# Feature tiles between adjacency turns, a different order of slot sums, and type one-hots made once

**Profile.** The page is one execution under the profiler, slowest core; times in us unless marked ns, Lnnn a source line. Parts: engine busy times, 40 slices in busy tenths (PEclk is TensorE's granted clock), DMA queues, the critical chain, the costliest instruction groups (busy, mean ns, idle before and its releaser), DMA issues.

```text
span 6643.0 us, 80210 instructions
## 1 busy us (share of the span) xinstructions
PE 4141.7 (62%) x24589; PEld 2808.9 (42%) x24589; DVE 5348.2 (81%) x7868; ACT 1875.4 (28%) x3874; POOL 2826.2 (43%) x2522
## 2 busy tenths in 40 slices
PE   3522223225776777777777755568888888655554
PEld 1422222223334333333333322257877787544443
DVE  7566666674333999999999989989995999599999
ACT  1166666783111222222222221211111111111111
POOL 3777777600002555555555455546553666000000
PEclk6555555557885877877887766689997999555555
DMA  1111111010000111111111111122221222133332
GB/s 37 39 33 35 35 24 30 20 54 2 1 1 14 44 44 44 41 44 44 41 43 44 42 27 26 28 86 83 84 84 48 84 83 90 64 111 111 112 111 73
DMA packets 192174, 342.46 MB, mean 52 GB/s; under 512 B 71414, under 2 KB 116106, under 8 KB 191267
## 3 DMA queue, kind: packets, MB, share of 16 engines
q1 hardware_dynamic: 130067, 315.83, 14.2%
q0 software_dynamic: 61712, 21.50, 2.6%
HBM read 267.74 MB, written 75.91 MB: 52 GB/s over the span
## 4 chain that ended last, share of the span: by engine, by line
DVE 45%; PE 28%; issue 18%; ACT 4%; POOL 4%; DVEq 1%; DMA 1%; SPq 0%; POOLq 0%; ACTq 0%
PE ps L898 8%; DVE arena L1572 7%; PE ps L838 4%; PE ps L1033 3%; DVE arena L1698 3%; DVE arena L1836 3%; PE ps L985 3%; POOL arena L683 2%; DVE arena L1911 2%; DVE arena L1866 2%; DVE arena L1905 2%; DVE arena L1720 2%; DVE arena L1709 2%; DVE arena L1727 2%; PE ps L772 2%
## 5 line engine op out<-in xcount | busy, mean ns | idle before, releaser
L638 POOL DMA_INDIRECT arena<-h_tab,arena x808 | 886.8, 1097 | 1602.2 <-DMA h_tab<-nodes 805.2
L628 POOL DMA_INDIRECT sorted_d<-arena x808 | 852.1, 1055 | 303.1 <-issue 256.5
L898 PE MATMUL ps<-arena,ident 128*128 128x512 f32 x1616 | 894.4, 704 | 40.8 <-DVE arena L1727 40.8
L1033 PE MATMUL ps<-arena 128*128 128x128 f32 x6000 | 822.2, 297 | 56.1 <-DVE arena L1866 51.1
L1033 PEld LDWEIGHTS ps<-arena 128*128 128x128 f32 x6000 | 765.8, 208 | 71.0 <-issue 65.9
L1006 PE MATMUL ps<-arena 128*128 x6000 | 548.1, 205 | 291.4 <-issue 276.6
L1698 DVE TENSOR_TENSOR arena<-ps,arena 128x1024 f32<-128x1024 f32 (+1 forms) x504 | 577.2, 1187 | 144.6 <-PE ps L879 130.8
L1572 DVE TENSOR_TENSOR arena<-arena,ps 128x128 f32 x1500 | 428.9, 286 | 257.1 <-PE ps L810 102.6
L810 PE MATMUL ps<-arena 128*128 128x128 bf16 x1500 | 226.4, 306 | 648.9 <-DVE arena L1551 568.1
L681 POOL TENSOR_TENSOR arena<-arena 128x160 f32<-128x160 f32 x300 | 380.2, 1267 | 560.6 <-ACT arena L1281 560.6
L1006 PEld LDWEIGHTS ps<-arena 128*128 128x128 bf16 x6000 | 431.9, 105 | 422.8 <-issue 333.2
(11 more groups left out here) (379 smaller groups left out, 7463.0 us busy)
## 6 DMA issues: line engine op xcount, KB each, us to landing
arena<-rows_d SPq DMA_DIRECT2D x300, 640.0 KB, 4.0
comb_d<-arena SPq DMA_DIRECT2D x101, 384.0 KB, 2.8
feat_d<-nodes SPq DMA_DIRECT2D x101, 200.0 KB
arena<-feat_d SPq DMA_DIRECT2D x101, 200.0 KB
arena<-h_tab,arena POOLq DMA_INDIRECT x983, 2.7
sorted_d<-arena POOLq DMA_INDIRECT x808
arena<-fresh_d SPq DMA_DIRECT2D x101, 64.0 KB, 2.8
ef_d<-in_edge_attr_dram SPq DMA_DIRECT2D x1, 6445.0 KB
```

The lines of the kernel that those rows point to most:

```text
L628: g.indirect_dma_start(sorted_d, bass.IndirectOffsetOnAxis(idx[:, c:c + 1], axis=0), rec[:, s, t, :], None).then_inc(S(f"scattered{t % 2}" ...
L638: g.indirect_dma_start(hsrc[:, t % 3, s, :], None, h_tab[0], bass.IndirectOffsetOnAxis(from_i[:, c:c + 1], axis=0)).then_inc(S(f"hsrc_in{t ...
L898: mm = pe.matmul(ps[:, 4, :], ident[:, :], terms[:, t % 2, slot, :], start=slot == 0, stop=slot == SLOTS - 1)
L1033: mm = pe.matmul(acc[:, bass.ds(to[c // GRP], P)], ohe[:, (n - 1) % 2, c, :], spread[:, (n - 1) % 2, c, :], start=False, stop=False, skip_ ...
```

**Timings so far.**

- median of 3 runs: 6641.4 us (6640.76 to 6642.6)
- profiled execution / its span: 6644.78 us / 6643.0 us
- DVE busy: 5348.2 us, 81%
- PE busy: 4141.7 us, 62%
- POOL busy: 2826.2 us, 43%
- ACT busy: 1875.4 us, 28%
- adjacency windows begin (first, last): 365.8 us, 1496.6 us
- relational spreads begin (first, last): 4396.5 us, 5658.0 us

**Reference program.**

```python
def reference(x, src, dst, edge_attr_16, edge_type_8, edge_weight, ...):
    # 1: three rounds of normalised neighbour sums (degree counts and edges; 128 channels)
    #    msg = h[row] * norm[:, None]; agg = segment_sum(msg, col) ; layer norm
    # 2: attention over edges, weights made from the edge's 16 features
    w_m = (efeat @ W_msg + b_msg).reshape(E, 16, 16)
    w_a = (efeat @ W_attn + b_attn).reshape(E, 16, 16)
    e1, e2 = w_m * feat[src][:, :, None], w_a * feat[src][:, :, None]
    ex = exp(e2 - segment_max(e2, dst)[dst])
    ft = segment_sum(e1 * ex / segment_sum(ex, dst)[dst], dst).sum(axis=1)
    # 3: two relational convolutions, 8 edge types
    for r in range(8):
        msg += where((edge_type == r)[:, None], x[src] @ W[r], 0)
    agg = segment_sum(msg * norm[:, None], dst) + x @ root + bias
    # 4: an edge reaction: edge_weight * xi * xj / (5 + 0.9 xi + 0.1 xj), summed by src
```

**Modification.** Features: 21 tiles are made ahead of the first window, and from there six in each window, one after turns 0, 4, 8, 12, 16 and 20. PE turns a tile one turn later, ACT copies it three turns later. There are two stack buffers. SP stores all tiles of a window behind that window's load; the counts' row is loaded by window. In the attention, one slot-sum pair instead of two stands ahead of weigh pairs 2 and 3; in the groups after it, weigh pairs 0 and 1 of the next group are moved ahead of that group's next turn. In the relations, the type one-hots of all 1500 chunks are made once, in bf16; to make room for them, three buffers of the last layer share memory with the relations' buffers, and the last layer's second kind of row load waits for the relations' end.

```diff
-EARLY, STEP = 12, 9
+EARLY, STEP = 21, 6
+AHEAD = 3
-def tiles_of(w):
-    done = min(TILES, EARLY + STEP * w) if w else 0
-    return range(done, min(TILES, EARLY + STEP * (w + 1)))
+def tile_behind(g):
+    w, i = divmod(g, WTURNS)
+    t = EARLY + STEP * w + i // GRP
+    return t if i >= 0 and i % GRP == 0 and i // GRP < STEP and t < TILES else None
...
-        stack = lay2([SLOTS, KS], BF16)
+        stack = lay2([2, SLOTS, KS], BF16)
-        rel_type = lay([2, UCH, REL])
+        rel_type = lay([NCH, REL], BF16)
...  SP
+            for t in range(EARLY):
+                store_features(t)
             for w in range(NWIN):
-                tiles = tiles_of(w)
-                for t in tiles[:len(tiles) // 2]:
-                    store_features(t)
                 load_window(w)
                 if w:
                     store_rows(w - 1)
-                for t in tiles[len(tiles) // 2:]:
+                for t in range(EARLY + STEP * w, min(TILES, EARLY + STEP * (w + 1))):
                     store_features(t)
...
+                    if m == 0:
+                        sp.wait_ge(S("unit_summed"), 2 * UNITS)
                     load_row(1, dstT, m, m, "ohdT_made", m - 2, "dstT_in")
...  PE, window_products
                     mm.then_inc(S("cnt_mm"), 1)
+                    if i and tile_behind(g - 1) is not None:
+                        turn_features(tile_behind(g - 1))
...  PE, attention
             for t in range(TILES):
                 if t:
                     sum_slots(t - 1, 0)
-                    sum_slots(t - 1, 1)
                 weigh(t, 2)
                 weigh(t, 3)
                 if t >= 2:
                     turn_back(t - 2, 0)
                 if t:
-                    sum_slots(t - 1, 2)
-                    sum_slots(t - 1, 3)
+                    for j in range(1, 4):
+                        sum_slots(t - 1, j)
...  PE, groups
+            weigh_group(0, (0, 1))
             for b in range(BLOCKS):
-                weigh_group(b)
+                weigh_group(b, (2, 3))
                 if b:
                     sum_group(b - 1)
+                if b + 1 < BLOCKS:
+                    weigh_group(b + 1, (0, 1))
                 if b + 2 < BLOCKS:
                     turn_group(b + 2)
...  ACT
+                    if i >= AHEAD and tile_behind(g - AHEAD) is not None:
+                        copy_features(tile_behind(g - AHEAD))
...  DVE
-                if t:
-                    dve.wait_ge(S("stack_turned"), t)
+                if t >= 2:
+                    dve.wait_ge(S("stack_turned"), t - 1)
...  DVE, add_window
+                    if tile_behind(g) is not None:
+                        features(tile_behind(g))
...  DVE, relations
+            step(v.tensor_tensor(rel_type, bc(iota_f[:, 0:REL].unsqueeze(1), [P, NCH, REL]), bc(recs[:, :, 2:3], [P, NCH, REL]),
+                                 ALU.is_equal))
-                    types = recs[:, u * UCH:(u + 1) * UCH, 2:3]
-                    step(v.tensor_tensor(rel_type[:, n % 2, :, :], bc(iota_f[:, 0:REL].unsqueeze(1), [P, UCH, REL]),
-                                         bc(types, [P, UCH, REL]), ALU.is_equal))
```

More of the change, by code:

```diff
@@ L217, in gnn_program @@
         typeoh = lay2([WCH, REL], BF16)
-        cnt_row = lay2([TURNS], I32)
+        cnt_row = lay2([WINS, WTURNS], I32)
         ohs = lay2([2, GRP, P], BF16)
@@ L337, in gnn_program @@
         srcT = lay([3, UCH * P], BF16)
-        dstT = lay([3, UCH * P], BF16)
         ohsT = lay([2, UCH * P], BF16)
-        ohdT = lay([2, UCH * P], BF16)
         h3 = lay([BLOCKS, 3 * CH], BF16)
@@ L346, in gnn_program @@
         d48_row = lay([TURNS], I32)
+        rel_at = lay.at
         ohe = lay([2, UCH, P])
-        rel_type = lay([2, UCH, REL])
         spread = lay([2, UCH, HID])
+        rel_type = lay([NCH, REL], BF16)
         rows3 = lay([2, UCH, 3 * CH])
@@ L352, in gnn_program @@
         react = lay([2, UCH, CH])
+        lay_rea = Lay(rel_at)
+        dstT = lay_rea([3, UCH * P], BF16)
+        ohdT = lay_rea([2, UCH * P], BF16)
         def three_parts(k):
@@ L357, in gnn_program @@
         recs_b = lay([NCH], BF16)
-        ohe_b = lay([2, UCH, P], BF16)
+        ohe_b = lay_rea([2, UCH, P], BF16)
         msg = lay([2, UCH, 3 * CH], BF16)
@@ L504, in load_window @@
                 sp.dma_start(adj_row[0:1, w % WINS, :], tab_d[0:1, w * WCH:(w + 1) * WCH]).then_inc(S(f"recw_in{w % WINS}"), 16)
+                sp.dma_start(cnt_row[0:1, w % WINS, :], turn_d[0:1, w * WTURNS:(w + 1) * WTURNS]).then_inc(S(f"recw_in{w % WINS}"), 16)
             def store_rows(w):
@@ L510, in store_rows @@
                                  row_out[0:WCH, w % 2, k * P:(k + 1) * P]).then_inc(S(f"row_out{w % 2}"), 16)
-            sp.dma_start(cnt_row[0:1, :], turn_d[0:1, :]).then_inc(S("adj_rows_in"), 16)
             sp.wait_ge(S("dense_out"), 10)
@@ L787, in turn_features @@
                 for s in range(SLOTS):
-                    mm = pe.transpose(bank_b(1 + t % 2)[0:KS, s * P:(s + 1) * P], stack[:, s, :], ident_b[:, :])
+                    mm = pe.transpose(bank_b(1 + t % 2)[0:KS, s * P:(s + 1) * P], stack[:, t % 2, s, :], ident_b[:, :])
                 mm.then_inc(S("stack_turned"), 1)
             def window_products(w):
-                pe.wait_ge(S(f"recw_in{w % WINS}"), 32 * (w // WINS + 1))
+                pe.wait_ge(S(f"recw_in{w % WINS}"), 48 * (w // WINS + 1))
                 if w:
@@ L799, in window_products @@
                 _, cols = nc.values_load_multi_w_load_instructions(
-                    cnt_row[0:1, w * WTURNS:(w + 1) * WTURNS], engines=[ENG.PE], min_val=0, max_val=(BLOCKS - 1) * REL,
+                    cnt_row[0:1, w % WINS, :], engines=[ENG.PE], min_val=0, max_val=(BLOCKS - 1) * REL,
                     skip_runtime_bounds_check_because="the table holds block numbers that the DVE clamps to the last block")
@@ L818, in window_products @@
                     mm.then_inc(S("cnt_mm"), 1)
+                    if i and tile_behind(g - 1) is not None:
+                        turn_features(tile_behind(g - 1))
+            for t in range(EARLY):
+                turn_features(t)
             for w in range(NWIN):
-                for t in tiles_of(w):
-                    turn_features(t)
                 if w == 0:
-                    pe.wait_ge(S("adj_rows_in"), 16)
                     pe.wait_ge(*VAT("adj_diag_set"))
@@ L962, in turn_group, with weigh_group @@
                 mm.then_inc(S("group_turned"), 1)
-            def weigh_group(b):
+            def weigh_group(b, pairs):
                 t = TILES + b
                 pe.wait_ge(S("featB_copied"), b + 1)
-                for j in range(4):
+                for j in pairs:
                     n = 4 * t + j
@@ L1150, in dst_rows @@
                 a.activation(ohd[:, g % 2, :], dist, ACT.Relu, scale=-0.5, bias=fifty[:, 0:1]).then_inc(S("ohd_made"), 1)
+            for t in range(EARLY):
+                copy_features(t)
             for w in range(NWIN):
-                for t in tiles_of(w):
-                    copy_features(t)
                 act.wait_ge(S("row_turned"), w + 1)
@@ L1158, in _ @@
                 a.copy(row_out[0:WCH, w % 2, :], ps[0:WCH, 0, 0:2 * P]).then_inc(S("row_copied"), 1)
-                act.wait_ge(S(f"recw_in{w % WINS}"), 32 * (w // WINS + 1))
-                for g in range(w * WTURNS, (w + 1) * WTURNS):
+                act.wait_ge(S(f"recw_in{w % WINS}"), 48 * (w // WINS + 1))
+                for i in range(WTURNS):
+                    g = w * WTURNS + i
                     dst_rows(g)
+                    if i >= AHEAD and tile_behind(g - AHEAD) is not None:
+                        copy_features(tile_behind(g - AHEAD))
             for k in range(2):
@@ L1529, in features @@
                 dve.wait_ge(S(f"ef_in{t % 3}"), 16 * (t // 3 + 1) + (16 if t == FULL else 0))
-                if t:
-                    dve.wait_ge(S("stack_turned"), t)
-                stack_rows(stack, ef_in[:, t % 3, :].rearrange("p (s c) -> p s c", s=SLOTS), same[:, :, t], ef_kept, SLOTS,
+                if t >= 2:
+                    dve.wait_ge(S("stack_turned"), t - 1)
+                stack_rows(stack[:, t % 2, :, :], ef_in[:, t % 3, :].rearrange("p (s c) -> p s c", s=SLOTS), same[:, :, t], ef_kept, SLOTS,
                            "kept_made", "stack_made", t + 1)
@@ L1554, in add_window @@
             def add_window(w):
-                dve.wait_ge(S(f"recw_in{w % WINS}"), 32 * (w // WINS + 1))
+                dve.wait_ge(S(f"recw_in{w % WINS}"), 48 * (w // WINS + 1))
                 if w:
@@ L1572, in add_window @@
                         done(v.tensor_tensor(cell, cell, ps[:, 5 + g % 3, k * P:(k + 1) * P], ALU.add), "adj_added", GRP * g + k + 1)
+                    if tile_behind(g) is not None:
+                        features(tile_behind(g))
+            for t in range(EARLY):
+                features(t)
             for w in range(NWIN):
```

(4 more changed lines are left out.)

**Estimate beforehand.** DVE (VectorE) was taken to bound all three places. Gains of 75 (adjacency), 120 (attention) and 60 us (relations) sum to 255 us, so 6641 - 255 = 6386 us, 8 times in 10 between 6310 and 6460 us.

**After the run.** Change in run time: -3.5%.

The changed kernel takes 6411.8 us (median, 6409.4 to 6413.3) against 6642.0 us: ratio 0.9652, 95% interval 0.9639 to 0.9665. That is 230 us less; the forecast was 6386 us. The profiled execution spans 6410.8 us against 6643.0 us.

What follows compares the result with a forecast made beforehand.

Steps and rivals of the forecast that it cites:

- adjacency: Feature tiles and adjacency windows: two stacks and a later PE turn remove VectorE's waits, 105 - 28 = about 75 us net.
- attention: Attention tiles: with one slot-sum pair ahead, nearly all of VectorE's 130.8 us wait for the third weight pair goes, 120 us.
- relations: Relational units: dropping 150 type comparisons gains 98 us, less 15 for one whole comparison and 20 for new waits, about 60.
- The wait removed: Adjacency: VectorE's wait after each feature tile until PE has turned it, 104.9 us in 82 waits, nearly all to go.
- the 28 us given back for the late window loads: Adjacency: the next window's load queues behind the sixth feature store on SP, 2 us for each of 14 windows.
- VectorE's waits for PE at the additions: Adjacency: 102.6 us, mostly at a window's start, expected to stay since PE still turns the window's records first.
- the comparison's 98.1 us: Relations: cost of 150 type comparisons on a VectorE that hardly waits (28.5 us before the spreads), counted as gain.
- 20 us for new waits: Relations: the shorter unit leaves less slack for PE, ACT and POOL, so 20 us are taken off the gain.

**Why the prediction was right, and where two of its terms were wrong.**

**The total held; two terms missed in opposite ways.** The forecast was 6386 us with 6310 to 6460 us as its range; 6411.8 us were measured. The sum was 75 (adjacency) + 120 (attention) + 60 (relations) = 255 us. The stretches of the traces show about 110, 116 and 4 us. The main cause of the 230 us is two gaps of VectorE that were closed: behind the slot sums in the attention (116 us), and behind each feature tile and at the starts of the windows in the adjacency (110 us). That the total came within 26 us is in part luck: the adjacency won 35 us more than forecast, the relations 56 us less.

**Attention: right.** The prediction read a gap of 1.26 us in each tile before the third weigh pair, behind eight slot-sum passes, and took 120 us for it. The stretch is 116.0 us shorter, and with two slot-sum pairs ahead of the weigh pairs again, and nothing else changed, the kernel took 6528.7 us, 117 us more. VectorE's gap in a tile of the changed kernel at 2905 us is 0.23 us, and this wait over the whole kernel went from 130.8 to 16.8 us. What is left goes with PE's lower clock level: in that tile PE runs the slot sums ahead of the pair, its weight loads wait 1.16 us for VectorE's first product, and it runs the pair, all at a granted clock of 0.50 (1.2 GHz; 2901 to 2905.5 us). From 2907 us on, the clock is 1.00 (2.4 GHz). At 0.50 the four weigh matmuls take 1.96 us; in the kernel before, behind eight slot-sum passes and at 1.00, they took 1.03 us.

**Adjacency: the gain was right in kind and forecast 35 us too small.** The wait removed was right: from 300 us of the span on, 104.9 us of waits for PE's turn went to 1.2 us. The wrong term is the 28 us given back for the late window loads. PE did wait 23.5 us for them. But VectorE's waits for PE at the additions fell, from 102.6 to 81.1 us, where the prediction held them fixed because PE turns a window's records first. In the kernel before it didn't: behind a burst, it turned the burst's last tile first, and ACT copied that tile first. So begins such a window, and below it one with no burst ahead:

```profile
455.00 0.99 DVE L1558 TENSOR_TENSOR arena<-iota_f,arena 128x800 bf16<-128x800 f32 x1
...
455.02 1.09 PE L788 MATMUL ps<-ident_b,arena 128*100 128x128 bf16 x8 [2.16 <-DVE arena L1526]
...
455.91 0.63 PE L797 MATMUL ps<-ident,arena 128*100 128x128 f32 x2
...
462.99 1.55 DVE L1572 TENSOR_TENSOR arena<-arena,ps 128x128 f32 x4 [5.80 <-PE ps L810]
```

```profile
1494.09 0.66 PE L797 MATMUL ps<-ident,arena 128*100 128x128 f32 x2
...
1496.64 0.99 DVE L1558 TENSOR_TENSOR arena<-iota_f,arena 128x800 bf16<-128x800 f32 x1
...
1500.60 1.54 DVE L1572 TENSOR_TENSOR arena<-arena,ps 128x128 f32 x4 [1.76 <-PE ps L810]
```

VectorE waited 2.98 to 6.05 us for the first product in nine windows behind a burst, and at most 1.91 us in the five without one and in the first window, ahead of which it has other work. In the changed kernel these waits are 0.19 to 4.12 us, late load included. Over the 15 starts that is 56.1 us before and 34.6 us after, the whole 21.5 us; the other 46 us of the waits, some 0.8 us every fifth turn, are in both kernels. Two smaller items went the other way: VectorE's waits for the edge features (1.4 to 11.2 us) and its unexplained idle time ("issue") ahead of the additions (2.5 to 11.4 us).

The prediction gave the credit to two stacks and the place together. With the place alone (one stack) the kernel took 6425.8 us and its windows 1031.9 us from first to last, as in the changed kernel (1033.0); with two stacks alone, between the windows, 6469.4 us and 1088.8 us. The place alone is worth the 98 us of the windows; the second stack adds 17 us ahead of the first window. Two stacks in a burst hand much of the wait on to the loads of the edge features (66.4 us).

**Relations: the term was wrong, 60 us forecast and 4 us won.** The prediction took the comparison's 98.1 us for VectorE's own work, since VectorE hardly waited, and took 20 us for new waits. The step that failed is to read busy time as work: the comparison takes 0.31 us at its shortest and 0.65 us in the mean, and about half of the 98.1 us (an estimate, 150 times the difference) was time in which an addition of POOL had its turn. The additions of POOL and the instructions of VectorE shown below exclude each other. In the changed kernel, over one unit's edge one-hot (VectorE's comparison of 2560 elements) and its two spreads (VectorE's products with the type one-hot), from the timeline:

```profile
4303.75 3.14 DVE L1855 TENSOR_TENSOR arena<-iota_f,arena 128x2560 f32<-128x2560 f32 x1
...
4304.89 2.40 POOL L687 TENSOR_TENSOR arena<-arena 128x160 f32<-128x160 f32 x1 [0.68 <-ACT arena L1293]
...
4306.82 1.83 DVE L1879 TENSOR_TENSOR arena<-arena 128x1280 f32<-128x1280 bf16 x1
4307.38 1.65 POOL L689 TENSOR_TENSOR arena<-arena 128x160 f32<-128x160 f32 x1
...
4309.06 1.82 DVE L1879 TENSOR_TENSOR arena<-arena 128x1280 f32<-128x1280 bf16 x1 [0.42 <-POOL arena L689]
```

The first addition, started inside the one-hot, ends 0.40 us behind it (4307.29 against 4306.89), and the spread behind it takes 1.83 us where a free one takes 1.49. The second ends only behind that spread, and the next spread waits 0.42 us for it. Four such passes (turns of POOL's additions between VectorE's instructions) stand in each unit. In the kernel before, one was charged to the comparison (0.66 us), and the second addition followed at once:

```profile
4612.31 0.66 DVE L1861 TENSOR_TENSOR arena<-iota_f,arena 128x160 f32<-128x160 f32 x1
4612.88 0.53 POOL L683 TENSOR_TENSOR arena<-arena 128x160 f32<-128x160 f32 x1
4613.01 3.14 DVE L1866 TENSOR_TENSOR arena<-arena 128x1280 f32<-128x1280 f32 x2
```

There two additions got through around one short instruction: the first spread took 1.74 us, the second 1.48 us, and neither waited. Without the comparison the same passes stretch the spreads (from 479.8 to 511.9 us over 300, 32.1 us more) and make them wait for POOL (from 23.3 to 83.1 us, 59.8 us more). With the 12.7 us of the one comparison for all chunks, and 9.5 us less in the edge one-hots, 98.1 us became 98.1 - 32.1 - 59.8 - 12.7 + 9.5 = 3 us, close to what the stretches say (16.3 - 12.6 = 3.7 us).

The runs bear this out from three sides. With the comparison put back into every unit the kernel took 6417.5 us, against 6411.8 us the same within the intervals. With half of POOL's additions left out it took 6342.6 us, 69 us less, and with the comparison as well 6331.7 us: the passes set the unit, the comparison didn't, and with two of the four gone PE seems the next limit (its scatters wait 9.1 us in all, 46.2 us with four). And a tiny VectorE instruction added to each unit cost its own 0.15 us (22 us in all) at either of two places, while an exchange of VectorE's two one-hots cost nothing (6411.5 us), and won nothing, though POOL then waited 145 us less for ACT's copies. So a chain from PE over ACT to POOL that comes too late isn't what set the unit. My theory in between, that the comparison had only left an opening at the right place, fell by these last runs: there the passes moved, and their sum stayed.

The Trainium skill, page "SBUF — State Buffer", section "Who interferes with whom", says that a VectorE instruction with two SBUF inputs contends with a GpSimd instruction that reads SBUF, that the ports they share are an exclusive lock, and that issue order decides who blocks. The trace agrees: POOL's addition takes 0.52 us at its shortest, and 2.99 us where it started inside an edge one-hot of the kernel before, behind which it ended by 0.38 us.

What stays open: beside the short comparison the passes were some 30 us cheaper in all than at the spreads. This is an estimate: of the comparison's 98.1 us, about 50 us were passes at 0.33 us each, so 48 us were its own; its return cost 18 us (5.7 us measured, and the 12.7 us of the one comparison that it replaced). The rows show where a part may lie: two additions cost 0.35 and 0.26 us around the comparison (0.66 against 0.31 us, 1.74 against 1.48 us), and 0.34 and 0.42 us where the second one makes a spread wait. This wasn't split further.

**What to carry to other kernels.**

Before a VectorE instruction is removed for its time, look at POOL: where the two exclude each other, part of a "busy" VectorE instruction is POOL's pass, and that part moves to the neighbour instead of going away (98 us of busy time gave 4 us here). Its shortest time in the trace, against its mean, shows how much that may be. Work that hands a buffer from engine to engine was cheaper strewn among other work than in bursts: among the turns one buffer was enough for the windows (1031.9 us from first to last), in bursts two were not (1088.8 us). And a gap of one engine behind another's queue was worth nearly its full length where the queue's work could move into idle time (1.26 us in a tile, 130.8 us of waits in all, 117 us of the time).

**What the runs showed that was not expected.**

POOL's addition of 128x160 elements ends 0.38 to 0.40 us behind the VectorE instruction that it started beside, in the rows looked at with one of 1.17 us and with one of 3.14 us. It adds about 0.33 us to the next VectorE instruction, or 0.42 us of waiting. The source one-hots, in bf16 and with one tensor as input, take 0.88 us free and 1.17 us beside a pass, much as the instructions with two inputs do.

The page of the changed kernel puts 12% of the chain that ended last on the scatter of the edges by POOL, where the kernel before had none of it. SP's queue waited for scatters 2.1 us in all, at most 0.4 us at once, so this share is a chain through work that ran beside the windows, not a wait.
